# The last unit by halves of two samples, and another order of work in the first and last units

## What was changed

In the last unit (k = NU-1) projections go by halves: first all six projections of samples 0 and 1 (256 columns), then those of 2 and 3, with the scores of each half behind its projections. The mask, exponent and contexts of samples 0 and 1 move from step NU into step NU-1, and statistics, normalisation, residual and final layernorm of the last unit go by halves. VectorE takes over the affine part of samples 2 and 3 of the last unit and one low part of values from GpSimd; half of the residual of the group before moves into step NU-1. The output of the last group leaves in three transfers instead of two. At the start the low parts of the layer-1 projection weights move from the end of unit 0 into unit 1, their high parts ahead of those of `wlin`; in units 1, 2, 30 and 31 `v_bias(0)` stands ahead of `masked(1)`.

```diff
@@ SyncE, the end
-            sp.wait_ge(dve_out, 2)
+            sp.wait_ge(act_out, 4 * (NG - 1) + 2)
             sp.dma_start(out_g[NG - 1][:, 0:2, :], z[:, 0:2, :]).then_inc(d_out, 16)
-            sp.wait_ge(act_out, 4 * (NG - 1) + 2)
-            sp.dma_start(out_g[NG - 1][:, 2:4, :], z[:, 2:4, :]).then_inc(d_out, 16)
+            sp.wait_ge(dve_out, 1)
+            sp.dma_start(out_g[NG - 1][:, 2:3, :], z[:, 2:3, :]).then_inc(d_out, 16)
+            sp.wait_ge(act_out, 4 * (NG - 1) + 3)
+            sp.dma_start(out_g[NG - 1][:, 3:4, :], z[:, 3:4, :]).then_inc(d_out, 16)
@@ TensorE
+                def projection_half(o, half):
+                    ch, side = divmod(o, 2)
+                    nth = 6 * half + o
+                    need(pe, dve_nlo, 6 * k + nth - 2)
+                    two = slice(2 * half, 2 * half + 2)
+                    for c in range(KC):
+                        last = product3(ps_n[o % 3][:, 0:2 * P],
+                                        (w_hi[layer][side][:, c, ch * P:(ch + 1) * P],
+                                         w_lo[layer][side][:, c, ch * P:(ch + 1) * P],
+                                         hT_hi[hb][:, c, two, :], hT_lo[hb][:, c, two, :]),
+                                        c == 0, c == KC - 1)
+                    last.then_inc(pe_n, 1)
...
                 if not this:
-                    for q in range(G):
-                        context(q)
+                    context(2)
+                    context(3)
                     return
                 if not after:
                     values(0)
-                    projection(0)
-                    projection(1)
-                    for q in range(G):
-                        context(q)
-                        projection(2 + q)
+                    for o in range(4):
+                        projection_half(o, 0)
+                    context(0)
+                    context(1)
+                    projection_half(4, 0)
+                    context(2)
+                    context(3)
+                    projection_half(5, 0)
+                    pe.wait_ge(act_c, 4 * k)
                     values(1)
-                    for q in range(G):
-                        scores(q, (0, 1, 2))
+                    scores(0, (0, 1, 2))
+                    scores(1, (0, 1, 2))
+                    for o in range(4):
+                        projection_half(o, 1)
+                    context(0, NU)
+                    projection_half(4, 1)
+                    context(1, NU)
+                    projection_half(5, 1)
+                    scores(2, (0, 1, 2))
+                    scores(3, (0, 1, 2))
                     values(2)
                     values(3)
@@ ScalarE, end of unit 0
                 if k == 0:
+                    w_hi_parts(1, [c_sb[1][:, 0:KC, 0:H], y_out[:, 0:KC, :]])
                     for c in range(KC):
                         wlin_hi_part(1, c)
-                    w_hi_parts(1, [c_sb[1][:, 0:KC, 0:H], y_out[:, 0:KC, :]])
@@ VectorE: new low parts (ScalarE's n_high_half writes n_hi over the same slices)
+                def v_low_last():
+                    need(dve, act_vhi, 4 * k)
+                    n = k - 1
+                    nc.vector.tensor_tensor(v_lo[n % 2][:, 3, 0:H], vb[:, 1, :], v_hi[n % 2][:, 3, 0:H].bitcast(F32),
+                                            ALU.subtract).then_inc(dve_vlo, 1)
+                def n_low_half(o, half):
+                    ch, side = divmod(o, 2)
+                    need(dve, act_nhi, 6 * k + 6 * half + o + 1)
+                    two = slice(2 * half, 2 * half + 2)
+                    nc.vector.tensor_tensor(n_lo[:, ch, two, side, :],
+                                            ps_n[o % 3][:, 0:2 * P].rearrange("p (q i) -> p q i", q=2),
+                                            n_hi[:, ch, two, side, :].bitcast(F32),
+                                            ALU.subtract).then_inc(dve_nlo, 1)
@@ VectorE, step NU - 1 (its new end) and step NU, as they are after the change
+                    masked(0, NU)
+                    affine(1, normed)
+                    n_low_half(0, 1)
+                    n_low_half(1, 1)
+                    centre(2, normed)
+                    n_low_half(2, 1)
+                    affine(2, normed)
+                    residual(0, normed)
+                    n_low_half(3, 1)
+                    residual(1, normed)
+                    n_low_half(4, 1)
+                    stats(0, NU)
+                    n_low_half(5, 1)
+                    stats(1, NU)
+                    aggregate(NU, 0)
+                    centre(0, NG - 1)
+                    centre(1, NG - 1)
+                    return
+                if k == NU:
+                    masked(1)
+                    v_bias(2)
+                    layernorm_scalars(NU, 0)
+                    affine(0, normed)
+                    affine(1, normed)
+                    v_bias(3)
+                    residual(2, final)
+                    v_low_last()
+                    residual(3, final)
+                    final_scalars(final)
+                    residual(0, normed)
+                    residual(1, normed)
+                    stats(2)
+                    stats(3)
+                    aggregate(NU, 1)
                     final_shift(final)
+                    centre(2, normed)
+                    centre(3, normed)
+                    layernorm_scalars(NU, 1)
+                    affine(2, normed)
+                    affine(3, normed)
+                    final_scalars(normed, 0)
+                    residual(2, normed)
+                    residual(3, normed)
+                    final_shift(normed, 0)
+                    final_scalars(normed, 1)
+                    final_shift(normed, 1)
+                    final_apply(2, normed)
                     return
@@ VectorE, the other units
                 if before:
                     masked(0)
+                if late(k) or late(k - 1):
+                    v_bias(0)
                     masked(1)
-                v_bias(0)
+                else:
+                    if before:
+                        masked(1)
+                    v_bias(0)
...
                     v_bias(1)
+                    if k == 1:
+                        w_lo_part(1, 0, c_sb[1][:, 0:KC, 0:H])
                     if final is not None:
                         residual(0, final)
                     v_bias(2)
+                    if k == 1:
+                        w_lo_part(1, 1, y_out[:, 0:KC, :])
...
                 if k == 0:
                     for c in range(KC):
                         wlin_lo_part(1, c)
-                    w_lo_part(1, 0, c_sb[1][:, 0:KC, 0:H])
-                    w_lo_part(1, 1, y_out[:, 0:KC, :])
```

More of the change, by code:

```diff
@@ L88, in gnn_resnorm_kernel @@
         warm = sb("warm", [P, G])
-        half = sb("half", [P, G])
+        root = sb("half", [P, G])
         mhalf = sb("mhalf", [P, G])
@@ L117, in c_bank @@
         def c_bank(q, k):
-            return ps_c if k < NU or q % 2 == 0 else ps_n[2]
+            if k == NU:
+                return ps_n[0] if q == 3 else ps_c
+            return ps_v[1] if k == NU - 1 and q % 2 else ps_c
         d_x = [sem(f"d_x{s}") for s in range(2)]
@@ L160, in gnn_resnorm_kernel @@
         dve_vb = sem("dve_vb")
+        dve_vlo = sem("dve_vlo")
         dve_nlo = sem("dve_nlo")
@@ L223, in summed, with samples @@
             return y_out if g < NG - 2 else c_sb[unit_of(g, 1) % 2]
+        def samples(s, half):
+            return slice(2 * half, 2 * half + 2) if s == NU else slice(0, G)
         def on_dve(g):
-            return 2 * (g + 1) + (g >= NG - 2)
+            return 2 * (g + 1) + (g >= NG - 2) + 2 * (g >= NG - 1)
         def norms(n):
@@ L349, in _ @@
             load_x(2)
-            sp.wait_ge(dve_wlo, 9)
+            sp.wait_ge(dve_wlo, 8)
             load_xres(0)
@@ L426, in first_values @@
                                 last.then_inc(pe_v, 1)
+                def projection_half(o, half):
[10 more added lines that the diff above has]
+                    last.then_inc(pe_n, 1)
                 def projection(o):
                     ch, side = divmod(o, 2)
-                    if k == 0 and o < 2:
-                        pe.wait_ge(dve_wlo, 4 + side)
+                    if k in (0, 2) and o < 2:
+                        pe.wait_ge(dve_wlo, (9 if k else 4) + side)
                     need(pe, dve_nlo, 6 * k + o - 2)
@@ L441, in scores @@
                 def scores(q, chunks):
-                    need(pe, dve_nlo, 6 * k + 2 * chunks[-1] + 2)
+                    need(pe, dve_nlo, 6 * k + 2 * chunks[-1] + 2 + (6 if k == NU - 1 and q > 1 else 0))
                     if q % 2 == 0 and chunks[0] == 0:
@@ L451, in scores, with context @@
                         last.then_inc(pe_u, 1)
[L453 to L459, removed]
+                def context(q, s=k):
+                    need(pe, pool_elo, 2 * (s - 1) + q // 2 + 1)
```

(151 more changed lines are left out.)

63 lines of the change are left out of this document (30 added, 33 removed).

## The computation

```python
h = x                                            # (64, 128, 384)
for l in range(2):
    u = left(h, h @ W_left[l].T) , right(h, h @ W_right[l].T)   # scores over sqrt(384), picked by triangle
    e = exp(u) * adj
    h_lin = h @ W_lin[l].T + b_lin[l]
    ctx = (e / (e.sum(2) + 1e-10)) @ h_lin
    h = relu((ctx - mean) / (std + 1e-3) * ln_a[l] + ln_b[l])
out = layernorm(x + h)
```

## Baseline

| what | value |
|---|---|
| time, median of 3 runs | 846.0 us (845.72 to 846.69) |
| the profiled execution: its time, its span | 846.42 us, 844.7 us |
| TensorE matmul busy | 818.7 us, 97% |
| VectorE busy | 685.3 us, 81% |
| ScalarE busy | 478.3 us, 57% |
| GpSimd busy | 404.8 us, 48% |
| chain that ended last | TensorE 92%, VectorE 3%, all else 5% |

### Profiler output for the unedited kernel

How to read it: one execution, slowest core, us unless ns; L and a number is a source line. 1 busy time by engine, 2 the same in 40 slices (tenths; PEclk the granted TensorE clock), 3 DMA queues, 4 the chain that set the end, 5 groups by cost and what they waited for, 6 DMA issues and landing times.

```text
span 844.7 us, 13375 instructions
## 1 busy us (share of the span) xinstructions
PE 818.7 (97%) x4492; PEld 743.4 (88%) x4492; DVE 685.3 (81%) x1375; ACT 478.3 (57%) x853; POOL 404.8 (48%) x407
## 2 busy tenths in 40 slices
PE   8899999999999999999999999999999999999990
PEld 7788999889999988999988999988999998899880
DVE  5747687888889798888879888788888979889777
ACT  5445464755646575474756647475564657546633
POOL 2232354454644455464455545445464445646334
PEclk9999999999999999999999999999999999999995
DMA  8710311414224032421503242141422404151102
GB/s 235 196 24 14 80 22 29 104 44 88 88 60 116 17 80 81 88 88 38 137 11 79 88 88 89 30 102 45 89 88 59 117 17 109 38 125 38 38 1 74
DMA packets 126435, 62.35 MB, mean 74 GB/s; under 512 B 98976, under 2 KB 126112, under 8 KB 126368
## 3 DMA queue, kind: packets, MB, share of 16 engines
q1 hardware_dynamic: 126368, 61.50, 28.8%
HBM read 37.88 MB, written 12.58 MB: 60 GB/s over the span
## 4 chain that ended last, share of the span: by engine, by line
PE 92%; DVE 3%; issue 1%; DMA 1%; ACT 1%; POOL 1%; SPq 0%; POOLq 0%; ACTq 0%; DVEq 0%
PE ps_n L385 16%; PE ps_n L387 16%; PE ps_n L386 15%; PE ps_v L385 7%; PE ps_v L387 7%; PE ps_v L386 7%; PE ps_u L385 5%; PE ps_u L387 5%; PE ps_u L386 5%; PE ps_c L385 3%; PE ps_c L386 3%; PE ps_c L387 3%; DMA y_out<-in_L_gnn_W_right_dram 1%; DVE c_sb L899 0%; DVE um L815 0%
## 5 line engine op out<-in xcount | busy, mean ns | idle before, releaser
L1169 POOL TENSOR_TENSOR v_lo<-vb,v_hi 128x384 fp32r<-128x384 f32 x128 | 134.0, 1047 | 150.5 <-ACT v_hi L594 150.4
L608 ACT ACTIVATE n_hi<-ps_n 128x512 fp32r<-128x512 f32 x192 | 114.5, 597 | 144.8 <-PE ps_n L387 144.5
L834 DVE TENSOR_TENSOR n_lo<-ps_n,n_hi 128x512 fp32r<-128x512 f32 x192 | 131.7, 686 | 79.4 <-ACT n_hi L608 79.4
L385 PE MATMUL ps_v<-wlinT_hi,hT_hi 128*128 128x384 f32 x384 | 129.9, 338 | 3.9 <-DVE vb L828 3.8
L1181 POOL TENSOR_TENSOR std<-mv,half 128x4 f32<-128x4 f32 x32 | 39.2, 1224 | 192.6 <-DVE mv L849 192.6
L387 PE MATMUL ps_v<-wlinT_hi,hT_lo 128*128 128x384 f32 x384 | 129.4, 337 | 0.0
L386 PE MATMUL ps_v<-wlinT_lo,hT_hi 128*128 128x384 f32 x384 | 129.2, 336 | 0.0
L594 ACT ACTIVATE v_hi<-vb 128x384 fp32r<-128x384 f32 x128 | 66.5, 521 | 83.9 <-DVE vb L828 83.9
L385 PE MATMUL ps_n<-hT_hi,wL_hi 128*128 128x512 f32 x288 | 112.9, 392 | 0.3 <-DVE wL_lo L792 0.3
L387 PE MATMUL ps_n<-hT_hi,wL_lo 128*128 128x512 f32 x288 | 113.1, 393 | 0.0
L386 PE MATMUL ps_n<-hT_lo,wL_hi 128*128 128x512 f32 x288 | 113.1, 393 | 0.0
(11 more groups left out here) (119 smaller groups left out, 1872.8 us busy)
## 6 DMA issues: line engine op xcount, KB each, us to landing
x_in<-in_x_dram SPq DMA_DIRECT2D x60, 192.0 KB, 3.9
out_dram<-y_out SPq DMA_DIRECT2D x15, 768.0 KB, 6.5
x_res<-in_x_dram SPq DMA_DIRECT2D x14, 768.0 KB, 5.4
h_full<-c_sb SPq DMA_DIRECT2D x224, 48.0 KB, 2.0
adjT<-in_adj_dram SPq DMA_DIRECT2D x64, 64.0 KB, 3.6
adj_in<-in_adj_dram SPq DMA_DIRECT2D x16, 256.0 KB, 2.9
x_in<-in_x_dram SPq DMA_DIRECT2D x3, 768.0 KB, 5.0
c_sb<-in_L_gnn_W_left_dram SPq DMA_DIRECT2D x2, 576.0 KB, 6.8
```

The costliest lines, as they stand in the source:

```text
L385: nc.tensor.matmul(dst, s_hi, m_hi, start=first, stop=False)
L608: nc.scalar.activation(n_hi[:, ch, :, side, :], ps_n[o % 3][:, :].rearrange("p (q i) -> p q i", q=G), ACT.Copy).then_inc(act_nhi, 1)
L834: nc.vector.tensor_tensor(n_lo[:, ch, :, side, :], ps_n[o % 3][:, :].rearrange("p (q i) -> p q i", q=G), n_hi[:, ch, :, side, :].bitcast(F32),
L1169: nc.gpsimd.tensor_tensor(v_lo[n % 2][:, q, 0:H], vb[:, q % 2, :], v_hi[n % 2][:, q, 0:H].bitcast(F32), ALU.subtract)\
```

## Forecast, written ahead of the run

The prediction took TensorE (97% busy) to bound the kernel nearly everywhere, and VectorE's work to fill the tail. 846.0 - 5.0 (early) - 1.3 (tail) gave about 839.7 us, 837.0 to 842.5 in 8 cases of 10.

## Timing with the edit

Change in run time: -0.41%.

The kernel after takes 842.29 us (median of 6 runs, 841.78 to 842.93), the kernel before 845.84 us (median of 6, the three on record among them): ratio 0.9959, 95% interval 0.9946 to 0.9971. That is 3.55 us less, with an interval from 2.5 to 4.6 us. The profiled execution has a span of 840.3 us, 4.4 us under that of before.

What follows compares the result with a forecast made beforehand.

Steps and rivals of the forecast that it cites:

- The early term: Units 1 and 2: TensorE's waits for `vb` and the slow products behind them go, 5.0 us gained.
- The pause in unit 1: Unit 1: TensorE's next value product started at 40.94 instead of about 37.92 us, 3.0 us lost.
- the slow products behind it: Unit 1, after the pause: nine products to that sample 0.31 us apart, another 1.3 us lost.
- the idle time of 0.72 us: Unit 2: the same wait of TensorE for `vb` cost 0.7 us, expected to go.
- the two edits that the forecast let work in unit 1: Unit 1: splits come behind two `v_bias`, and `v_bias(0)` ahead of `masked(1)`; part of the 5.0 us.
- The tail: Last unit: later second mask, shorter stretch to the last `fshift`, fewer applies and smaller stores; about -1.3 us together.
- All three terms: Tail: second mask about 2.4 us later, stretch to last `fshift` 18 us from 20.8, applies and stores 0.9 us less.
- The second mask: Last unit: comes about 2.4 us later, for two contexts ahead, costlier narrow projections and the last `n_low_half` behind residuals.
- The step that failed here: Last unit: the last `n_low_half` stands behind residuals, one of three reasons for a second mask about 2.4 us later.
- The stretch from there to the last `fshift`: Tail, second mask to last `fshift`: VectorE needed 20.8 us almost without idling; estimated at 18 us after the change.
- Fewer applies and smaller stores: End of the kernel: one apply instead of two per engine and smaller stores give 0.9 us.
- The way to slower that was named: Late weight load holds TensorE's start of unit 1 (3 us), and residuals starve last-unit products to half pace: 849 us.

## Review

### Why the prediction was right, and where its sum was off

The forecast was 839.7 us, 837.0 to 842.5; measured were 842.29 us, in the range and near its slow end. The forecast gain was 6.3 us, the measured one 3.55 (2.5 to 4.6). The direction and the main cause were foreseen. That the time still lies in the range is in part luck: two terms were each off by about 1.5 us to the slow side, and an early gain larger than counted made up 0.66 us of it.

**The main cause was named rightly.** The gain comes from an early wait of TensorE for `vb`, the values with their bias, whose making frees the PSUM bank of the next values. In unit 1 of the kernel before, VectorE split two layer-1 weights ahead of the bias of the first values, and TensorE stood 2.85 us for the bank. With nothing but these splits moved (their low parts behind two bias operations, their high parts ahead of those of `wlin`) the kernel took 841.45 us against 846.16 (ratio 0.9946, 0.9931 to 0.9961), and unit 1 fell from 31.14 to 26.48 us. With nothing but the last unit by halves it took 846.23 us (ratio 0.9998, 0.9989 to 1.0007).

**The early term was a little too small:** 5.0 us forecast, 4.67 + 0.99 = 5.66 us measured in units 1 and 2. The pause in unit 1, 3.0 us by the starts of the products, was right; the slow products behind it were counted only to the end of that sample, 1.3 us, and cost 4.67 - 3.02 = 1.65 us, as the slow pace went on into the projection. In unit 2 the idle time of 0.72 us was taken for the cost; but idle time is counted from the end of a product that overlaps the next one, and by the starts (69.23 to 70.29 us, where others are 0.17 us apart) the pause was 0.89 us, with 0.1 us at the first product behind it. The granted clock of TensorE before was 1.00 of 2.4 GHz up to the end of the 2.85 us without work, 0.50 of it, the level of 1.2 GHz, from 41.3 to 44.3 us, and 1.00 again from 44.63 us; after, it was 1.00 all through unit 1. The Trainium skill, page "TensorE: Matmul & The Clock Gate", section "Wait — 56ns, not 53.3ns?", gives starts N / 1.2 GHz apart at the low level, which makes an estimate of 0.320 us for 384 columns; the trace agrees with 0.31 to 0.32 us. Of the two edits that the forecast let work in unit 1, the order of `v_bias(0)` and `masked(1)` did nothing there: with the splits moved alone `vb` came at 36.02 us, with the order changed too at 36.01 us. It was worth its 0.99 us in unit 2 only.

**A loss was missed altogether.** The forecast counted the new order of `v_bias(0)` and `masked(1)` as a gain where it removes a wait, and did not look at unit 30, where the same line acts. There TensorE had no wait to lose; VectorE, busy for 23 of 27 us, now idles 1.50 us for values that are not made, everything behind it is late, and the unit takes 28.24 us instead of 26.65. With the old order put back in unit 30 alone the unit took 26.64 us and the kernel 839.94 us against 846.16 (ratio 0.9934, 0.9922 to 0.9947).

**The tail was forecast at -1.3 us and came to +0.2 us** (48.51 to 48.73 us from the start of unit 31 to the end); with the halves alone the kernel was as fast as before. All three terms had the right sign:

- The second mask comes 3.09 us later in the unit, not 2.4. The two contexts ahead of it took 1.17 us; 108 products of 256 columns at 0.119 us took 12.9 us where 54 of 512 at 0.229 took 12.4; TensorE's pauses for high and low parts grew from 0.70 to 2.00 us by the starts. The step that failed here is that the last low part is late because it stands behind residuals on VectorE. With the two residuals moved away the mask came only 0.21 us earlier and the wait for the low part shrank from 1.17 to 0.93 us. By the rows the rest comes from the scores, which follow straight on the last projection and wait for its own two parts, where nine value products stood between before; no run tested this alone.
- The stretch from there to the last `fshift` fell to 18.72 us, not 18. It is filled with VectorE's own work: with two residuals and their statistics moved into it, 2.02 us of busy time, it grew by 2.08 us, to 20.81, and the ratio to the kernel before rose from 0.9934 to 0.9964. A cost that the forecast left out is that of a pair of affine operations, which took 2.42 us beside GpSimd, where a like pair took 1.14 us later on without it: with one of GpSimd's operations given to VectorE the pair took 1.61 us and the stretch 0.36 us less. Where the other half of the 0.7 us lies is open.
- Fewer applies and smaller stores gave 0.81 us; 0.9 was forecast.

Over the whole last unit VectorE's busy time rose from 35.52 to 39.32 us, as it took affine work over from GpSimd and does its small operations twice. Dividing the unit moved work ahead of the last mask, but TensorE reached that mask later by more than the stretch behind it became shorter.

**The sum:** -5.66 + 1.59 + 0.22 = -3.85 us, and -0.55 us from the start before unit 1, which varies from run to run, make the 4.40 us between the two spans. The forecast -5.0 - 1.3 was off by the missed unit and the tail, each about 1.5 us, and 0.66 us the other way in the early term. The way to slower that was named (a late weight load, and starved last products at half pace) did not come about: the splits of `wlin` were done by 33.4 us, and the last unit ran at a granted clock of 1.00 up to its second mask.

### What to carry to other kernels

Before an engine's queue is reordered, look at each unit in which the new order acts: putting an operation first helps where its input is there and another engine waits for its output, and costs idle time where its input is still being made. Work that no one needs yet, as the splits of the next layer's weights, belongs behind the operations that free a bank for TensorE. Dividing a last unit in two shortens the end only by what leaves the busiest engine's queue behind the last product; count what the division adds to that engine and to the way to the last product.

### What the runs showed of the hardware

VectorE's operations on two tiles of SBUF slow down while GpSimd works beside them: a pair of affine operations (128x384 each) took 2.42 us beside two operations of GpSimd of 1.00 and 1.04 us, 1.61 us with one of these taken away, 1.14 us with GpSimd idle. The Trainium skill, page "SBUF — State Buffer", section "SBUF: two separate sides", says that a VectorE operation with two SBUF inputs and a GpSimd operation that reads SBUF take a shared pair of ports in turn, the later one blocked until the other is done; the trace agrees that VectorE's pair is held up beside GpSimd, and does not show which of them held the ports when.

A value product whose weight load begins only together with it takes 0.28 us to the next start, where the others take 0.17, though the granted clock was 1.00. In unit 2 of the kernel before this is so at 70.29 us, behind a pause of 0.89 us, and at 66.47 us, where there was no pause and the load had waited 0.16 us for an input; the loads of the others begin 0.17 us ahead of their products. That the late load is the cause was not tested by itself.
